# Masks in a PSUM bank of their own, sums' products in rotating banks, and new instruction lists for all engines in an attention kernel on eight cores

## The diff under test

The bank "small" is gone. Its PSUM space is now "seen_ps", into which VectorE copies the mask of zeros and ones once; the mask products read it there and no longer in SBUF. The filler products write to the bank of z. The sums' products of pairs 0 to 6 (L) take a half of a rotating pair of banks, claimed and freed like a projection's; those of the last pair take both halves of a spare pair. The normalisation's pieces at the start, until now outside the lists, become steps (MO, VA, NA, NB on VectorE; DV, NN on ScalarE). The lists of all engines are new; TensorE's has D.0 to D.4 and F.0, F.1, F.5, F.6, F.7.

```diff
@@ -44,44 +44,43 @@
 WARM_UP = 4
 ORDER = {
     "pe": [
-        "D.0 D.1 X.0 D.2 D.3 D.4 K.0.0 F.0 X.1 D.5 D.6 F.1 Q.0 K.0.1 F.2 W1.1 B.0.0 D.7 B.0.1 B.0.2 F.3 V.0.1 V.0.3",
-        "B.0.3 B.0.4 Q.1 W1.0 B.0.5 K.1.0 K.1.1 Q.2 F.4 F.5 B.1.0 B.1.1 F.6 F.7 S.0.0 S.0.1 B.1.2 S.0.2 B.1.3 S.0.3",
-        "S.0.4 B.1.4 V.0.2 W1.2 W1.3 B.1.5 S.0.5 K.2.0 V.0.0 K.2.1 Q.3 B.2.0 B.2.1 PV.0.0 PV.0.1 PV.0.2 PV.0.3",
...
-        "B.7.1 PV.5.3 PV.5.4 B.7.2 B.7.3 S.6.2 PV.5.5 V.3.1 L.5 B.7.4 S.6.3 S.6.4 B.7.5 V.3.2 PV.6.0 PV.6.1 PV.6.2",
-        "PV.6.3 PV.6.4 S.6.5 S.7.0 S.7.1 S.7.2 S.7.3 PV.6.5 L.6 S.7.4 S.7.5 O.0 O.1 PV.7.0 PV.7.1 PV.7.2 PV.7.3",
-        "PV.7.4 LL.0 O.2 O.3 O.4 O.5 LL.1 LR.0 LR.1 PV.7.5 O.6 LO.0 LO.1",
+        "D.0 D.1 X.0 D.3 D.2 D.4 F.0 X.1 F.7 F.1 K.0.0 Q.0 W1.3 W1.2 V.0.2 B.0.0 B.0.1 W1.0 K.0.1 W1.1 K.2.1 K.1.1 V.1.3",
+        "B.0.2 B.0.3 F.6 K.1.0 V.0.1 Q.2 V.0.0 B.0.4 B.0.5 F.5 V.0.3 Q.1 W2 V.1.1 B.1.0 S.0.0 S.0.1 B.1.1 K.2.0 V.1.0",
+        "B.1.2 S.0.2 B.1.3 PV.0.0 B.1.4 S.0.3 S.0.4 B.1.5 S.0.5 K.3.1 Q.3 K.3.0 V.1.2 B.2.0 B.2.1 PV.0.1 PV.0.2 PV.0.3",
+        "B.2.2 S.1.0 B.2.3 PV.0.4 B.2.4 S.1.1 S.1.2 B.2.5 PV.0.5 S.1.3 S.1.4 B.3.0 B.3.1 PV.1.0 PV.1.1 PV.1.2 B.3.2 S.1.5",
+        "S.2.0 S.2.1 S.2.2 B.3.3 PV.1.3 PV.1.4 PV.1.5 B.3.4 S.2.3 S.2.4 B.3.5 S.2.5 K.4.0 Q.5 Q.4 K.5.0 K.4.1 V.2.2 K.5.1",
+        "L.0 B.4.0 B.4.1 PV.2.0 PV.2.1 PV.2.2 B.4.2 S.3.0 B.4.3 PV.2.3 PV.2.4 PV.2.5 B.4.4 S.3.1 S.3.2 B.4.5 PV.3.0 S.3.3",
+        "B.5.0 S.3.4 S.3.5 B.5.1 L.1 L.2 K.6.1 K.6.0 Q.6 V.2.1 B.5.2 B.5.3 PV.3.1 PV.3.2 PV.3.3 B.5.4 S.4.0 S.4.1 S.4.2",
...
+        "S.7.0 S.7.1 S.7.2 S.7.3 L.5 PV.6.0 PV.6.1 PV.6.2 PV.6.3 PV.6.4 PV.6.5 L.6 S.7.4 S.7.5 PV.7.0 PV.7.1 PV.7.2",
+        "PV.7.3 PV.7.4 O.0 LL.0 O.1 O.2 O.3 O.4 LL.1 O.5 LR.0 PV.7.5 LR.1 O.6 LO.0 LO.1",
     ],
     "act": [
-        "X.0 K.0.0 X.1 W1S Q.0 K.0.1 WS.0 W1.1 WS.1 EX V.0.1 V.0.3 Q.1 W1.0 K.1.0 K.1.1 Q.2 T.0 S.0.0 S.0.1 S.0.2",
...
-        "S.7.2 S.7.3 C.6 E.6 S.7.4 S.7.5 LE.0 LE.1",
+        "DV.0 NN.0 DV.1 X.0 NN.1 W1S X.1 WS.0 K.0.0 WS.1 Q.0 W1.3 W1.2 V.0.2 W1.0 K.0.1 W1.1 K.2.1 K.1.1 V.1.3 K.1.0",
+        "V.0.1 Q.2 V.0.0 EX Q.1 V.0.3 T.0 W2 V.1.1 S.0.0 S.0.1 K.2.0 V.1.0 S.0.2 S.0.3 S.0.4 S.0.5 K.3.1 Q.3 K.3.0 V.1.2",
+        "T.1 S.1.0 S.1.1 S.1.2 S.1.3 E.0 S.1.4 WS.2 T.2 S.1.5 S.2.0 S.2.1 S.2.2 WS.3 S.2.3 S.2.4 S.2.5 K.4.0 E.1 Q.5 Q.4",
...
+        "S.5.3 S.5.4 S.5.5 C.4 T.6 S.6.0 E.4 S.6.1 S.6.2 T.7 S.6.3 S.6.4 S.6.5 E.5 S.7.0 S.7.1 S.7.2 S.7.3 C.5 C.6 E.6",
+        "S.7.4 S.7.5 LE.0 LE.1",
     ],
     "dve": [
-        "X.0 K.0.0 X.1 Q.0 K.0.1 B.0.0 B.0.1 B.0.2 B.0.3 B.0.4 Q.1 W1S B.0.5 T.0 K.1.1 K.1.0 Q.2 B.1.0 B.1.1 M.0.0",
...
-        "M.5.3 RR.3 K.7.1 K.7.0 M.5.4 Q.7 B.7.0 M.5.5 B.7.1 B.7.2 RR.4 M.6.0 B.7.3 M.6.1 M.6.2 B.7.4 M.6.3 B.7.5",
-        "M.6.4 T.7 RR.5 M.6.5 M.7.0 M.7.1 M.7.2 G RR.6 M.7.3 M.7.4 A.7.4 M.7.5 LL.0 A.7.5 LL.1 LZ.0 LZ.1 LP LO.0",
-        "LO.1",
+        "MO.0 MO.1 VA.0 NA.0 MO.2 NB.0 MO.3 VA.1 NA.1 NB.1 X.0 X.1 K.0.0 Q.0 B.0.0 B.0.1 K.0.1 K.2.1 K.1.1 B.0.2 W1S",
+        "B.0.3 K.1.0 Q.2 B.0.4 B.0.5 T.0 Q.1 B.1.0 M.0.0 B.1.1 K.2.0 B.1.2 B.1.3 B.1.4 B.1.5 M.0.1 T.1 M.0.2 M.0.3 K.3.1",
+        "Q.3 K.3.0 B.2.0 M.0.4 B.2.1 M.0.5 B.2.2 B.2.3 B.2.4 B.2.5 M.1.0 M.1.1 T.2 M.1.2 B.3.0 B.3.1 M.1.3 B.3.2 M.1.4",
...
+        "T.7 M.6.3 M.6.4 M.6.5 RR.4 M.7.0 M.7.1 M.7.2 M.7.3 G RR.5 M.7.4 M.7.5 RR.6 LL.0 A.7.4 A.7.5 LL.1 LP LZ.0 LZ.1",
+        "LO.0 LO.1",
...
@@ -141,14 +140,15 @@
     for kind in ("PV", "B", "S", "O", "LL", "LR", "LO"):
         of_kind = [e for e in order_pe if e[0] == kind]
         assert of_kind == sorted(of_kind)
+    halves = set(work) | {("L", p) for p in range(PAIRS - 1)}
     piece_no = {e: n for n, e in enumerate([e for e in order_pe if e[0] == "B"])}
 
     entry, free_pairs, in_pair, before = {}, [0, 1, 2], {}, {}
     for at, e in enumerate(order_pe):
-        if e in entry or (e[0] not in ("X", "K", "Q", "V", "W1", "W2", "S", "B", "O") and e != ("PV", PAIRS - 1, 0)):
+        if e in entry or (e[0] not in ("X", "K", "Q", "V", "W1", "W2", "L", "S", "B", "O") and e != ("PV", PAIRS - 1, 0)):
             continue
         members = [e]
-        if e in use and order_pe[at + 1] in use:
+        if e in halves and order_pe[at + 1] in halves:
             members = [e, order_pe[at + 1]]
         if e[0] in ("O", "PV"):
             members = [("O", p) for p in range(PAIRS - 1)] + [("PV", PAIRS - 1, 0)]
@@ -240,7 +240,7 @@
 
         pairs = [ctx.enter_context(nc.psum_tensor(f"pair{i}", [P, 2, BANK], F32)) for i in range(3)]
         z_ps = psum("z_ps")
-        small = psum("small")
+        seen_ps = psum("seen_ps")
 
 
         x_in = [sem(f"x_in{i}") for i in range(PARTS)]
@@ -311,7 +312,7 @@
         end = pairs[end_pair]
         spare = pairs[(end_pair + 1) % 3]
         finish = pairs[(end_pair + 2) % 3]
-        last_bank = [small, spare[:, 0, :]]
+        last_bank = [spare[:, 1, :], spare[:, 0, :]]
 
         last_z = [z_ps, end[:, 1, :]]
 
@@ -343,6 +344,8 @@
                 return exp_done, e[1] * NS + e[2] + 1
             if e[0] == "B":
                 return max_free, piece_no[e] + 1
+            if e[0] == "L":
+                return sums_free, e[1] + 1
             return free_of(e), halves_before[e] + 1
 
         ffn_through = (proj_full, use[("W2",)] + 1)
@@ -372,7 +375,7 @@
                 if e[0] == "RA":
 
                     p = e[1]
-                    sp.wait_ge(small_free, p + 1)
+                    sp.wait_ge(sums_free, p + 1)
                     sp.dma_start(recip[:, :], sums_wide[0:P:32, :]).then_inc(sums_in, 16)
                 if e[0] == "RB":
                     p = e[1]
...
@@ -485,7 +488,7 @@
             pe.wait_ge(warm_ready, 1)
             def keep_warm(times, width):
                 for _ in range(times):
-                    mm(small[:, 0:width], warm[:, 0:P], warm[:, 0:width], start=True, stop=True)
+                    mm(z_ps[:, 0:width], warm[:, 0:P], warm[:, 0:width], start=True, stop=True)
 
             keep_warm(WARM_UP, HALF)
 
@@ -495,7 +498,7 @@
                 if e[0] == "F":
                     pe.wait_ge(x_hi, 1)
                     for _ in (0, 1):
-                        mm(small[:, 0:HALF], xh[:, 0:P], xh[:, 0:HALF], start=True, stop=True)
+                        mm(z_ps[:, 0:HALF], xh[:, 0:P], xh[:, 0:HALF], start=True, stop=True)
                 if e[0] == "X":
                     n = e[1]
                     if n == 0:
@@ -614,14 +617,13 @@
                     last.then_inc(pv_done, 1)
                 if e[0] == "L":
                     p = e[1]
+                    claim(e)
                     pe.wait_ge(summing, (p + 1) * SUMS)
-                    if p:
-                        pe.wait_ge(small_free, p)
                     for k in range(4):
-                        last = mm(small[k * 32:(k + 1) * 32, OWN // 2:OWN], ones[:, :],
+                        last = mm(bank_of(e)[k * 32:(k + 1) * 32, 0:HALF], ones[:, :],
                                   acc[p % 2][:, k // 2, (k % 2) * (OWN // 2):(k % 2 + 1) * (OWN // 2)],
                                   start=True, stop=True)
-                    last.then_inc(small_full, 1)
+                    last.then_inc(sums_full, 1)
                 if e[0] == "O":
 
                     p = e[1]
@@ -633,6 +635,7 @@
                         last = mm(end[:, 0, :], wo_sb[:, p, :], z[:, p, :], start=(p == 0), stop=(p == LAST - 2))
                     else:
                         pe.wait_ge(exp_done, PAIRS * NS)
+                        pe.wait_ge(sums_free, LAST)
                         for i in (0, 1):
                             mm(finish[:, i, 0:HALF], wo_sb[:, p, :], z[:, p, i * HALF:(i + 1) * HALF],
                                start=True, stop=False)
@@ -643,8 +646,9 @@
 
                     i = e[1]
                     pe.wait_ge(summing, LAST * SUMS + (SUMS if i else SUMS_AFTER[FIRST_HALF_SLOTS - 1]))
-                    pe.wait_ge(small_free, LAST)
+                    pe.wait_ge(sums_free, LAST)
                     pe.wait_ge(max_free, PAIRS * NB)
+                    pe.wait_ge(exp_done, PAIRS * NS)
                     for n, (h, t) in enumerate(last_columns(i)):
                         last = mm(last_bank[i][:, n:n + 1], acc[LAST % 2][:, h, t * P:(t + 1) * P], ones[:, 0:1],
                                   start=True, stop=True)
...
             for e in order("act"):
+                if e[0] == "DV":
+                    deviation(e[1])
+                if e[0] == "NN":
+                    normalise(e[1])
                 if e[0] == "X":
                     n = e[1]
                     act.wait_ge(proj_full, use[e] + 1)
                     copy(xh[:, n * BANK:(n + 1) * BANK], bank_of(e)[:, :]).then_inc(x_hi, 1)
-                    if n == 0:
-                        deviation(1)
-                        normalise(1)
                 if e[0] == "EX":
```

(54 more changed lines are left out.)

## What the kernel has to compute

```python
xn = _layernorm(x, axis=-1)
k, q, v = (einsum('ihd,bpd->biph', W, xn) for W in (W_K, W_Q, W_V))
scores = einsum('biph,biqh->biqp', k, q)
attn = softmax(causal(scores) / sqrt(64), axis=-1)
z = einsum('biph,biqp->biqh', v, attn)
s = einsum('df,bqf->bqd', W_O, z_flat)
g = silu(relu(xn @ W1 + b1) @ W2 + b2)
out = x + s * g
```

## Where the time went without the edit

| what | value |
|---|---|
| runs, us | 162.9 (median), 161.79, 180.95 |
| the profiled execution, span of its slowest core | 158.3 us |
| spans of the 8 cores | 157.4 to 158.3 us |
| mean granted TensorE clock of each core | 0.994 to 1.000 |
| PE busy | 151.7 us (96%) |
| VectorE busy | 114.6 us (72%) |
| ScalarE busy | 98.6 us (62%) |
| GpSimd busy | 89.7 us (57%) |

### Its profile

One profiled execution on the slowest core, in us unless ns is written; L12 is line 12 of the kernel. 1 busy time (PEld: TensorE's weight loads), 2 busy tenths in 40 slices (PEclk: granted clock), 3 DMA queues, 4 the chain that ended last, 5 costly groups with the idle time before them and its releaser, 6 DMA issues.

```text
span 158.3 us, 3344 instructions; the slowest of 8 cores (157.4 to 158.3 us)
## 1 busy us (share of the span) xinstructions
PE 151.7 (96%) x1224; PEld 107.6 (68%) x1224; DVE 114.6 (72%) x286; ACT 98.6 (62%) x191; POOL 89.7 (57%) x87
## 2 busy tenths in 40 slices
PE   6999998999999999999999999999999999999990
PEld 5785866885588388368766678757856766867570
DVE  1766898995966671995549688995987791696654
ACT  3377678767587897358746874875697467940000
POOL 4236400595329561582980788387986298888410
PEclk9999999999999999999999999999999999999999
DMA  5797000000000000000002020021002010020201
GB/s 122 215 306 260 0 2 4 0 0 6 0 0 0 4 0 0 1 4 0 2 5 69 0 56 17 0 44 31 0 4 69 1 67 5 0 67 1 73 0 66
DMA packets 5372, 5.94 MB, mean 38 GB/s; under 512 B 2412, under 2 KB 3436, under 8 KB 5356
## 3 DMA queue, kind: packets, MB, share of 16 engines
q1 hardware_dynamic: 5068, 5.47, 12.0%
q10 hardware_dynamic: 288, 0.26, 0.5%
HBM read 5.41 MB, written 0.29 MB: 36 GB/s over the span
## 4 chain that ended last, share of the span: by engine, by line
PE 92%; DVE 4%; ACT 1%; issue 1%; DVEq 0%
PE pair L595 25%; PE z_ps L610 19%; PE pair L577 8%; PE small L488 5%; PE pair L473 4%; PE pair L633 3%; PE pair L542 3%; PE pair L482 3%; PE pair L478 3%; PE small L621 3%; PE pair L544 2%; PE pair L543 2%; PE pair L564 2%; PE pair L610 2%; PE small L498 1%; PE pair L509 1%
## 5 line engine op out<-in xcount | busy, mean ns | idle before, releaser
L450 POOL TENSOR_TENSOR acc<-acc,prob 128x768 f32<-128x768 f32 (+5 forms) x44 | 52.8, 1199 | 24.3 <-DVE prob L894 21.2
L752 ACT ACTIVATE prob<-pair 128x896 f32<-128x896 f32 (+4 forms) x48 | 37.1, 813 | 14.5 <-PE pair L595 14.4
L610 PE MATMUL z_ps<-prob,vals 128*64 128x256 f32 (+7 forms) x240 | 32.5, 406 | 0.0
L894 DVE SCALAR_TENSOR_TENSOR prob<-prob,consts_sb 128x128 f32<-128x128 f32 (+1 forms) x56 | 23.1, 441 | 10.1 <-ACT prob L752 10.1
L610 PEld LDWEIGHTS z_ps<-prob,vals 128*64 128x64 f32 x240 | 15.2, 136 | 15.5 <-issue 11.0
L878 DVE TENSOR_REDUCE part_max<-pair 128x2 f32<-128x1024 f32 x16 | 19.1, 1216 | 6.3 <-PE pair L577 6.2
L871 DVE CUSTOM_DVE_ANT_0 pair<-pair,consts_sb,part_max 128x256 f32<-128x256 f32 (+1 forms) x32 | 18.3, 621 | 3.9 <-PE pair L577 3.8
L595 PE MATMUL pair<-q_hi,k_hi 64*128 64x448 f32 (+7 forms) x128 | 20.9, 320 | 0.2 <-ACT prob L752 0.2
L670 ACT ACTIVATE less_max<-turned 4x128 fp32r<-4x128 f32 x64 | 19.6, 307 | 2.1 <-DVE turned L949 1.2
L595 PE MATMUL pair<-less_max,ones_r 64*128 64x448 f32 (+7 forms) x128 | 20.4, 311 | 0.0
L595 PE MATMUL pair<-q_hi,k_lo 64*128 64x448 f32 (+7 forms) x128 | 20.4, 311 | 0.0
(11 more groups left out here) (108 smaller groups left out, 261.3 us busy)
## 6 DMA issues: line engine op xcount, KB each, us to landing
tokens<-recip_rows SPq DMA_DIRECT2D x14, 128.0 KB, 2.9
early<-wqkv SPq DMA_DIRECT2D x3, 384.0 KB, 8.5
wo_sb<-wo SPq DMA_DIRECT2D x1, 512.0 KB, 9.0
tokens<-x ACTq DMA_DIRECT2D x2, 128.0 KB, 3.7
tokens<-x SPq DMA_DIRECT2D x2, 128.0 KB, 3.5
early<-w SPq DMA_DIRECT2D x1, 256.0 KB, 5.1
early<-wqkv SPq DMA_DIRECT2D x1, 256.0 KB, 5.2
w_sb<-w SPq DMA_DIRECT2D x1, 256.0 KB, 7.1
```

The costliest lines, as they stand in the source:

```text
L450: nc.gpsimd.tensor_tensor(a[:, :, q0:OWN], a[:, :, q0:OWN], prob[:, slot % RING, :, col:col + queries_of(j)], ALU.add)\
L610: last = mm(bank[lo_half(h), q0 % bank_queries(p):q0 % bank_queries(p) + q1 - q0], vals[(p // 2) % 2][:, j, (p % 2) * P + h * DH:(p % 2) * ...
L752: nc.scalar.activation(prob[:, slot % RING, :, 0:width], pair_of(e)[:, :, 0:width], ACT.Exp)\
L894: last = nc.vector.scalar_tensor_tensor(out=cut, in0=cut, scalar=HIGHEST, in1=seen, op0=ALU.min, op1=ALU.mult)
```

## Timing with the edit

Faster: a run takes 3.3% less time than it did.

The kernel after takes 155.88 us (median; 155.51 to 157.94 in four runs), the one before 162.34 us beside it. The ratio is 0.967, interval 0.958 to 0.975: faster by 3.3%, some 5.4 us. The medians lie further apart because they count executions in which some cores ran slow (180.95 us before, 157.94 after), and the ratio does not. The median span of the eight cores falls from 157.8 to 152.3 us.

The account below looks back on a forecast made before the run. The prediction took TensorE to bound the kernel. Start -2.5 us, end -1.1 us and mismatches of the new lists +0.3 us summed to -3.3 us, giving 159.6 us, range 157.6 to 162.3.

Parts of the forecast that it names:

- TensorE bounds the kernel: Whole kernel: TensorE's matmuls are 92% of the last chain; cheaper operations elsewhere pay only where TensorE waits or runs filler.
- The mask product from PSUM: VectorE's 441 ns product beside GpSimd's 1199 ns sums: both may shorten, some microseconds in all, hardly any on the chain.
- The start gains 2.5 us: Start of the lists: less filler and fewer waits before the first scores, with projections in the freed slots, -2.5 us.
- 2.2 of filler: Start: D and F steps go from 8 and 8 to 5 and 5, saving 1.3 plus about 0.9 us.
- 0.3 of waits: Start: some of the waits before the first scores should go too, 0.3 us.
- x's second half is normalised nearly a microsecond earlier: Start: x's second half ready nearly a microsecond earlier, making it likely that real work replaces filler.
- The end gains 1.1 us: Last chain: gate's product and sum with xq run before LZ; most of their 1.39 us leaves the chain, -1.1 us.
- The rotating banks and other mismatches of the new lists: Later B, S or K wait for ScalarE's copy, L.1 and L.2 share a pair; with other mismatches, +0.3 us.
- The other way that was named: Rotating banks make TensorE wait some 0.6 us in each of seven pairs, ending at 164.0 us; no separate chance given.

## Looking back

### Why the prediction was right in direction and too small

The measured cause, outright: the kernel got faster by its new lists, and the largest part that was isolated is their start. It puts projections that are not yet needed between the first row maxima, where TensorE used to run filler or wait for VectorE. Putting the old start back into the kernel after took 3.1 us of the 5.5 us of span away, 2.3 us of the time. And these lists pay only with the mask in PSUM: with that one operand back in SBUF, the same lists took 168.2 us, against 161.6 for the kernel before and 155.9 for the one after.

- **TensorE bounds the kernel, and other engines pay only where it waits.** Right: its matmuls are 92% of the chain that ended last before and 91% after, and the profile names no wait of TensorE over 0.1 us behind the normalisation in the kernel after.
- **The mask product from PSUM shortens it and GpSimd's sums, and buys slack only.** The direction was right and the weight was not. The product went from 441 to 298 ns, GpSimd's sums stayed at 1199 and 1193 ns. I read 441 ns as contention worth some microseconds off the chain, and gave the operand no term in the sum. It was a wait for the end of the GpSimd operation at work: with both inputs in SBUF a product that started inside one ended 151 ns behind it (median). The old lists dodged most of it, with GpSimd idle between the sums of a pair (24.3 us ahead of them, 6.1 after, while the idle time ahead of a pair's first sum rose from 25.7 to 40.3 us): 144 of 448 products started inside a GpSimd operation, 327 after. Put back into SBUF under the new lists, the operand brought waits of TensorE for VectorE and cost 12 us. What it is worth in the old lists, with nothing else changed, was not measured.
- **The start gains 2.5 us: 2.2 of filler, 0.3 of waits.** This is a term that was mis-sized, though its reason was right. Fillers (D and F steps and the four warm-up products ahead of them) took 10.0 us before and 8.3 after, 1.7 us less and not 2.2, since the five D that are left stretch over their own waits. The waits were the larger term: on core 7, TensorE's steps took 2.6 us less over their usual interval in the first 34 us, against the 0.3 that I gave them; the row-maximum steps of the whole kernel took 15.7 us before and 14.1 after. After 15 us of its real work, the time passed was 3.9 us less than before; the old start put back alone cost 3.1 us of span. I had priced what the profile calls filler, and not the small stretches of a busy TensorE, which show in no wait row.
- **x's second half is normalised nearly a microsecond earlier.** Wrong: its transposes ended at 10.1 us before and 10.3 after (medians). VectorE's two products of it started only 0.3 us earlier and then stood beside GpSimd's fills on six cores, where the first took 0.7 to 1.5 us in place of 0.34.
- **The end gains 1.1 us because the gate's product and sum go first.** Half the size and another reason. From the last matmul to the end 4.60 us became 3.99; with the old order of these two alone put back it was 4.14, and the time was 155.33 us. TensorE's last products cover them. What else shortened the end was not isolated; ScalarE's copy of the last z, 0.39 us, is no longer in the chain.
- **The rotating banks and other mismatches of the new lists cost 0.3 us.** This term failed by the most, and in its sign: less the start (3.1 us) and the end (0.6), the rest of the change gained 1.8 us of span. With the old start in the new kernel, 0.5 us was there after 15 us of TensorE's real work and 1.9 at its last matmul, and no kind of step gave more than 0.5 us of it. With the new lists TensorE shows no wait for ScalarE's copy of the sums. With the old lists and the same banks it waited 2.8 us for it at two places, and that kernel, PSUM masks and all, took 169.5 us against 161.5. What the banks cost inside the new lists alone was not isolated.

So of the 3.3 us forecast and the 5.5 measured in span, the start was put at 2.5 and is 3.1, the end at 1.1 and is 0.6, and the rest at a loss of 0.3 and is a gain of 1.8, whose cause stays open. (The other way that was named, 0.6 us of waits in each of seven pairs, comes to 163.8 us on top of the forecast and not 164.0; the trace shows no such wait.)

The parts do not add up; those tried alone are a loss. The new start put on the old kernel took 166.4 us against 161.6: it was 4.4 us ahead after 15 us of TensorE's real work and lost it where the borrowed projections were missing. PSUM masks with rotating banks on the old lists lost 5%, and with the new start on top 6%. PSUM masks on the old lists without the rotating banks were not tried: the mask needs a bank that no other engine touches, and the sums' products have to leave theirs. The Trainium skill's page PSUM — Partial Sum Buffer, section "PSUM bank collisions raise a hardware error", says that two engines may not use one bank in the same partitions at a time; no run here shows it.

### What to carry to other kernels

Price an operation that has both inputs in SBUF on VectorE while GpSimd works by what GpSimd is doing, not by its mean: here 284 ns alone, up to 2.2 us beside a long sum; an input that never changes can live in PSUM. Work that can be done early and depends on little is a stock that fills waits; spending it at the start leaves waits further on (2.1 us at one place here), so a list has to be judged as a whole, and TensorE's lag behind its own work shows the place better than the wait rows do. Where a change has several parts, test each in the presence of the others as well as alone: here the new start alone was slower by 2 to 3%, and the mask's new place with the rotating banks by 5%.

### What the runs showed of the hardware

- A VectorE product with two SBUF inputs that started inside a GpSimd operation ended a median 151 ns behind that operation's end, however long it was (up to 2.2 us for a 0.28 us product); with one input in PSUM it took 282 ns beside a busy GpSimd. GpSimd's own operations were hardly longer in either case (1192 and 1193 ns).
- A VectorE product with one tensor input, in SBUF (it normalises x; 0.34 us alone), took 0.7 to 1.5 us on six cores where it started beside GpSimd's three fills of SBUF in a row; it ended up to 0.1 us behind the last of them, not behind the one at work.
- Behind one wait of 2.1 us on TensorE, the granted clock of one core stood at 0.50 for some 4 us and of another at 1.00, in the same execution; their spans were 163.0 and 158.8 us.
